# A gated attention kernel whose late parts are moved one or two steps back

### What is the reference?

```python
# q = layernorm(x); k = v = ctx_1024
xg = concat([q, k, v], -1);  ig = xg @ igate_kernel + igate_bias;  fg = xg @ fgate_kernel + fgate_bias
cs = cumsum(log_sigmoid(fg))
log_D = where(ltr, cs - cs.T, -inf) + ig.T
max_log_D = max(log_D, axis=-1);  D = exp(log_D - max_log_D)
C = (q @ k.T / sqrt(DH)) * D
normalizer = maximum(abs(sum(C, -1)), exp(-max_log_D))
h = (C / (normalizer + EPS)) @ v                      # per head
h_norm = (h - mean) * rsqrt(var + 1e-05) * outnorm_scale
x = x + tanh(g_xattn[0]) * h_norm
x = x + tanh(g_ffn[0]) * (layernorm(x) @ sign(weight).T)
```

### What was edited?

The loop now begins at n=3, with three steps written out by hand. In step n the turn and FFN are those of batch n-3 (they were n-2), the final sum that of n-4 (n-3), the roots of the heads and the head norm those of n-2 (n-1). The groups of the chains are batches 0-2, 3-6, 7-10, 11-14, 15; batch 2 is thus in the first group, and a chain's parts lie in three successive steps. The row of maxima is zeroed on all 128 partitions for the first group, and `spread_m` contracts over 128 rows in place of 8. `norm1` is the last work of VectorE's step. One `keep_warm(1)` is gone from the start. At the end, batch 15's residual is computed by VectorE, the FFN results of batches 14 and 15 go to other banks, and the last batch is stored in two halves. Orders of loads, copies and masks follow the new steps.

```diff
-GROUPS = ((0, 2), (2, 6), (6, 10), (10, 14), (14, 16))
+GROUPS = ((0, 3), (3, 7), (7, 11), (11, 15), (15, 16))
...
+        def ps_ffn(n, k):
+            bank = bank_a[0] if n == B - 2 else bank_a[1] if n == B - 1 and k == 0 else bank_f
+            return bank[:, k * H:(k + 1) * H]
...
-            return n + 11
+            return n + 12
         def chain(n, part):
-            return {2: 2, 6: 3, 8: 4}.get(n - part) if n >= 2 else None
+            return {3: 2, 7: 3, 9: 4}.get(n - part)
...
-            nc.gpsimd.memset(zeros[:], 0.0).then_inc(zeros_ready, 1)
+            nc.gpsimd.memset(zeros[:], 0.0)
+            nc.gpsimd.memset(m_row[:, 0], 0.0).then_inc(zeros_ready, 1)
...
+                if n + 4 < B:
+                    centre_v(n + 4)
+                if n + 1 < B:
+                    mask(n + 1, 0)
+                if n - 2 < B - 1:
                     residual_scale(n - 2)
                     residual_add(n - 2)
-                if n + 1 < B:
-                    mask(n + 1, 0)
-                if n + 4 < B:
-                    centre_v(n + 4)
                 if n + 1 < B:
                     mask(n + 1, 2)
...
+            def last_residual(n):
+                dve.wait_ge(hn_done, n + 1)
+                dve.wait_ge(x2_done, n)
+                dve.wait_ge(scale_done, 1)
+                nc.vector.tensor_tensor(hsc[:], hn[:].rearrange("p k h d -> p k (h d)"),
+                                        scale_g[:].unsqueeze(1).to_broadcast([P, NBLK, H]), ALU.mult).then_inc(hsc_done, 1)
+                dve.wait_ge(hsc_done, n + 1)
+                nc.vector.tensor_tensor(X[:, n], hsc[:], X[:, n], ALU.add).then_inc(x2_done, 1)
...
-            for n in range(2, LAST):
-                if has(n - 3):
-                    final(n - 3)
+            head_max(1)
+            head_squares(1)
+            head_z(1)
+            for n in range(3, B + 1):
+                if chain(n, 0) is not None:
+                    gate_bias(chain(n, 0))
                 if has(n):
                     decay(n, 0)
                     decay(n, 1)
+                else:
+                    head_norm(n - 2)
+                final(n - 4) if has(n - 4) else None
+                if has(n):
+                    head_norm(n - 2)
+                if chain(n, 1) is not None:
+                    running_max(chain(n, 1))
                 if n + 9 < B:
                     stats1(n + 9)
+                if n < B:
+                    stats2(n - 3)
                 if has(n):
                     decay(n, 2)
                     decay(n, 3)
-                if has(n - 2):
-                    stats2(n - 2)
                 if chain(n, 0) is not None:
-                    gate_bias(chain(n, 0))
-                if chain(n, 1) is not None:
-                    running_max(chain(n, 1))
+                    log_forget(chain(n, 0))
                 if chain(n, 2) is not None:
                     max_exponent(chain(n, 2))
-                if has(n - 1):
-                    head_max(n - 1)
-                    head_squares(n - 1)
-                    head_z(n - 1)
+                head_max(n - 1)
+                head_squares(n - 1)
+                head_z(n - 1)
                 if n + 9 < B:
                     norm1(n + 9)
-                if chain(n, 0) is not None:
-                    log_forget(chain(n, 0))
-                if has(n - 1):
-                    head_norm(n - 1)
+            stats2(B - 3)
+            head_norm(B - 1)
+            last_residual(B - 1)
+            stats2(B - 2)
+            stats2(B - 1)
+            final(B - 3)
+            final(B - 2)
+            final(B - 1)
...
+            for n in range(3, B + 1):
                 p = n + 8
-                if chain(n - 1, 1) is not None:
-                    copy_cols(chain(n - 1, 1))
+                if chain(n, 1) is not None:
+                    copy_a(chain(n, 1))
                 if n + 1 < B:
                     decay_exp(n + 1, 0)
+                head_rsqrt(n - 2)
                 if has(p):
                     copy_qT(p)
+                if chain(n, 0) is not None:
+                    soft_forget(chain(n, 0))
                 if n + 1 < B:
                     decay_exp(n + 1, 1)
+                if n < B:
+                    copy_x2T(n - 3)
                 if has(p):
                     copy_rows(p)
                 if n + 1 < B:
                     decay_exp(n + 1, 2)
                 if chain(n, 1) is not None:
-                    copy_a(chain(n, 1))
-                if has(n - 2):
-                    copy_x2T(n - 2)
+                    copy_cols(chain(n, 1))
+                if n + 1 < B:
+                    decay_exp(n + 1, 3)
                 if has(p):
                     copy_gates(p)
-                if n + 1 < B:
-                    decay_exp(n + 1, 3)
-                if has(p + 1) or has(n - 2):
-                    row_rsqrt(n + 9, p + 1, n - 2)
-                if chain(n, 0) is not None:
-                    soft_forget(chain(n, 0))
-                if has(n - 1):
-                    head_abs(n - 1)
-                    squares(n - 1)
-                    norm_square(n - 1)
-                    head_rsqrt(n - 1)
+                if n == B:
+                    copy_x2T(n - 3)
+                head_abs(n - 1)
+                squares(n - 1)
+                if n < B:
+                    row_rsqrt(n + 9, p + 1, n - 3)
+                norm_square(n - 1)
                 if chain(n, 2) is not None:
                     exp_floor(chain(n, 2))
+            row_rsqrt(B + 9, -1, B - 3)
+            head_rsqrt(B - 1)
+            copy_x2T(B - 2)
+            row_rsqrt(B + 10, -1, B - 2)
+            copy_x2T(B - 1)
+            row_rsqrt(B + 11, -1, B - 1)
...
             def spread_m(n, h):
                 g, r = place(n)
-                w = rows_of(g)
                 pe.wait_ge(m_done, g + 1)
+                if n == 0:
+                    pe.wait_ge(cols_copied if h else a_copied, 1)
                 if n == 1:
                     pe.wait_ge(gates_copied, 4)
                     pe.wait_ge(qT_copied, 4)
                 elif n == 2:
                     pe.wait_ge(d_done, 8)
                 for v in range(2):
-                    last = nc.tensor.matmul(ps_m(n, h)[:, v, :], ident[0:w, r + h + v:r + h + v + 1].to_broadcast([w, P]),
-                                            m_row[0:w, g], start=True, stop=True)
+                    last = nc.tensor.matmul(ps_m(n, h)[:, v, :], ident[:, r + h + v:r + h + v + 1].to_broadcast([P, P]),
+                                            m_row[:, g], start=True, stop=True)
                 last.then_inc(m_spread, 1)
...
             def ffn(n):
                 pe.wait_ge(x2T_copied, n + 1)
-                pe.wait_ge(gates_copied, min(n + 11, B))
-                need(pe, out_done, 2 * n)
+                pe.wait_ge(gates_copied, min(n + 12, B))
+                need(pe, out_done, 2 * min(n, B - 3))
                 if n == 0:
                     pe.wait_ge(w_done, 1)
                 for k in range(NBLK):
+                    if n == B - 1 and k:
+                        pe.wait_ge(out_done, 2 * (n - 1))
                     for c in range(NCH):
-                        last = nc.tensor.matmul(bank_f[:, k * H:(k + 1) * H], x2T[n % 2][:, c, k * P:(k + 1) * P], w_ffn[:, c, :],
+                        last = nc.tensor.matmul(ps_ffn(n, k), x2T[n % 2][:, c, k * P:(k + 1) * P], w_ffn[:, c, :],
                                                 start=(c == 0), stop=(c == NCH - 1))
-                last.then_inc(ffn_done, 1)
+                    last.then_inc(ffn_done, 1)
...
             turn_gates(0)
-            keep_warm(1)
             gates(1)
...
-            for n in range(2, LAST):
+            turn_gates(10)
+            for n in range(3, B + 1):
                 p = n + 8
                 if has(n):
                     scores(n, 0)
                 if has(p):
                     turn_x(p)
-                if has(n - 1):
-                    values(n - 1, 0)
-                    values(n - 1, 1)
+                values(n - 1, 0)
+                values(n - 1, 1)
+                turn2(n - 3)
                 if has(p):
                     gates(p)
-                if chain(n, 1) is not None:
-                    summed_gates(chain(n, 1))
+                values(n - 1, 2)
                 if has(n):
                     scores(n, 2)
-                if has(n - 2):
-                    turn2(n - 2)
                 if has(p):
                     turn_gates(p)
-                if has(n - 1):
-                    values(n - 1, 2)
-                    values(n - 1, 3)
-                if has(n - 2):
-                    ffn(n - 2)
                 if chain(n, 1) is not None:
                     turn_cols(chain(n, 1))
+                values(n - 1, 3)
+                ffn(n - 3)
+                if chain(n, 0) is not None:
+                    summed_gates(chain(n, 0))
```

(226 more changed lines are left out.)

36 lines of the change are left out of this document (16 added, 20 removed).

### What did one profiled run look like?

One profiled execution on the slowest core, in us unless ns is written; L12 is line 12 of the kernel. 1 busy time (PEld: TensorE's weight loads), 2 busy tenths in 40 slices (PEclk: granted clock), 3 DMA queues, 4 the chain that ended last, 5 costly groups with the idle time before them and its releaser, 6 DMA issues.

```text
span 203.4 us, 3686 instructions
## 1 busy us (share of the span) xinstructions
PE 183.5 (90%) x1196; PEld 144.0 (71%) x1196; DVE 122.4 (60%) x361; ACT 104.5 (51%) x358; POOL 79.8 (39%) x92
## 2 busy tenths in 40 slices
PE   7799899799999999999999999998898898894953
PEld 6456475386778788887887878787687687694641
DVE  1966315191238267978796577787676676663421
ACT  2475543431264376776777675685585475141210
POOL 1023413010315317466383655747646526504130
PEclk9999755555555599999999999999999999998588
DMA  6999800049600006494551526435225221101011
GB/s 174 353 348 361 258 3 0 0 148 347 233 0 0 3 0 179 133 238 166 172 168 42 155 86 180 103 110 155 94 65 155 82 73 56 51 0 52 0 52 52
DMA packets 19842, 24.64 MB, mean 121 GB/s; under 512 B 1336, under 2 KB 18032, under 8 KB 19824
## 3 DMA queue, kind: packets, MB, share of 16 engines
q1 hardware_dynamic: 18592, 23.20, 37.0%
q10 hardware_dynamic: 1232, 1.22, 2.0%
HBM read 20.16 MB, written 4.25 MB: 120 GB/s over the span
## 4 chain that ended last, share of the span: by engine, by line
PE 52%; ACT 18%; DVE 13%; POOL 9%; issue 4%; DMA 2%; POOLq 1%; DVEq 0%
PE bank_x L716 10%; PE bank_a L811 8%; POOL X L291 5%; PE bank_n L796 5%; POOL hsc L286 4%; PE bank_f L845 4%; DVE ssq L386 4%; PE bank_f L745 4%; PE bank_n L828 3%; PE bank_n L827 3%; PE bank_n L826 3%; PE bank_f L752 3%; ACT x2T L618 3%; ACT D L592 3%; ACT sq L602 3%
## 5 line engine op out<-in xcount | busy, mean ns | idle before, releaser
L375 DVE TENSOR_TENSOR D<-bank_a,D 128x384 f32<-128x384 f32 x64 | 32.6, 550 | 27.3 <-PE bank_a L811 27.3
L280 POOL TENSOR_SCALAR_AFFINE_SELECT D<-D 128x512 f32<-128x512 f32 x32 | 20.8, 651 | 48.1 <-ACT D L593 48.1
L811 PE MATMUL bank_a<-QT,KT 64*128 64x256 f32 (+1 forms) x256 | 33.7, 388 | 4.8 <-DVE D L375 4.8
L286 POOL TENSOR_TENSOR hsc<-hn,scale_g 128x512 f32<-128x512 f32 x16 | 20.4, 1275 | 38.9 <-DVE hn L396 38.7
L811 PEld LDWEIGHTS bank_a<-QT,KT 64*128 64x128 f32 x256 | 24.8, 209 | 15.0 <-DVE D L375 6.9
L845 PE MATMUL bank_f<-w_ffn,x2T 128*128 128x256 f32 x128 | 34.5, 417 | 0.7 <-ACT x2T L618 0.7
L845 PEld LDWEIGHTS bank_f<-w_ffn,x2T 128*128 128x128 f32 x128 | 25.1, 206 | 4.1 <-ACT x2T L618 0.9
L827 PE MATMUL bank_n<-V,D 128*128 128x65 f32 x128 | 26.7, 293 | 0.0
L828 PE MATMUL bank_n<-V,D 128*128 128x65 f32 x128 | 26.7, 293 | 0.0
L826 PE MATMUL bank_n<-V,D 128*128 128x65 f32 x128 | 26.4, 291 | 0.0
L592 ACT ACTIVATE D<-m_all,cols 128x256 f32<-128x256 f32 x52 | 26.2, 504 | 0.0
(11 more groups left out here) (111 smaller groups left out, 270.8 us busy)
## 6 DMA issues: line engine op xcount, KB each, us to landing
m_all<-m_scratch SPq DMA_DIRECT2D x13, 512.0 KB, 4.3
X<-in_x SPq DMA_DIRECT2D x16, 256.0 KB, 7.5
ctx_in<-in_ctx SPq DMA_DIRECT2D x16, 256.0 KB, 6.2
out<-X SPq DMA_DIRECT2D x16, 256.0 KB, 2.3
KT<-in_ctxT SPq DMA_DIRECT2D x12, 256.0 KB, 7.7
KT<-in_ctxT ACTq DMA_DIRECT2D x4, 256.0 KB, 6.8
cb<-in_cb SPq DMA_DIRECT2D x1, 448.0 KB, 7.7
ca<-in_ca ACTq DMA_DIRECT2D x1, 171.0 KB, 3.6
```

Of the source, the lines that this page charges most:

```text
L280: nc.gpsimd.affine_select(out=diag, in_=diag, compare_op=ALU.is_ge, fill=0.0, base=0, pattern=[[0, 4], [1, P]], channel_multiplier=-1).the ...
L286: nc.gpsimd.tensor_tensor(hsc[:], hn[:].rearrange("p k h d -> p k (h d)"), scale_g[:].unsqueeze(1).to_broadcast([P, NBLK, H]), ALU.mult).t ...
L375: nc.vector.tensor_tensor(D[n % 3][:, h, 0:DW], bank_a[h % 2][:, 0:DW], D[n % 3][:, h, 0:DW], ALU.mult).then_inc(c_done, 1)
L811: last = nc.tensor.matmul(bank_a[v][:, lo:hi], KT[r, n % NK, h // 2, blk * P:(blk + 1) * P], QT[r, n % NQ, h // 2, blk * P:S], start=True, ...
```

### What were the times without the change?

| | before |
|---|---|
| time, median of 3 runs | 206.08 us (204.55 to 208.59) |
| profiled execution, its time | 205.08 us |
| profiled execution, its span | 203.4 us |
| TensorE busy (matmuls) | 183.5 us, 90% |
| VectorE / ScalarE / GpSimd busy | 122.4 / 104.5 / 79.8 us |
| mean granted TensorE clock | 0.857 |
| chain that ended last, by engine | TensorE 52%, ScalarE 18%, VectorE 13%, GpSimd 9% |

### What was predicted before the run?

TensorE was taken to bound most of the kernel, at half clock from 20 to 70 us, then in a loop through all engines. Terms of 3, 1, 2.5 and 1.1 us, 7.6 off 206.1, gave 198.5 us, range 188 to 205.

### Did it help?

The edit saved 14.4% of the run time.

The kernel after took 176.66 us, the median of 6 runs (175.3 to 184.08), against 206.8 us (204.55 to 208.63, 6 runs) for the kernel before. The ratio is 0.8559, 95% interval 0.8499 to 0.8618, and leaves out executions that took over 1.5% more than the fastest of the same kernel.

What follows compares the result with a forecast made beforehand.

Steps and rivals of the forecast that it cites:

- the open term: TensorE's clock, about 48 us of work at half rate: a 10 us later fall or earlier rise gives some 5 us, unsummed.
- the 7.6 us of the sum: Whole kernel: 3 us late loop, 1 earlier steps, about 2.5 and 1.1 at the end, off 206.1 us.
- What a microsecond of half clock costs: TensorE's half-clock stretch: shifting its fall or rise by 10 us gives some 5 us; 15 us longer costs 7 to 8.
- The slack in the late loop: Late loop after 70 us: one more step of slack takes back four steps of about 0.85 us idle TensorE, put at 3.
- One more microsecond from the earlier steps: Denser steps before the late loop: the same added slack gains 1 us.
- The tail: End of kernel: batch 14's turn and FFN fill a wait, about 2.5 us; VectorE operations replacing GpSimd's take off 1.1 us.
- batch 14's turn and FFN in the wait for batch 15's head: End of kernel, where TensorE idles 2.0 and 2.5 us: this work can now fill the wait, about 2.5 us.
- VectorE's residual: Last chain: two VectorE operations of an estimated 0.7 us each replace GpSimd's 2.55 us, taking off 1.1 us.
- The way to the other side: Half clock begins earlier or lasts about 15 us longer, first steps stall 4 us: 210 us; chance of over 2% slower 0.13.

### Why the forecast had the direction right and the size wrong

The forecast was 198.5 us, range 188 to 205, and 0.68 for a gain of over 2%; measured were 176.66 us, against 206.8 us before. The spans of the profiled executions are 203.4 and 174.9 us; the 28.5 us between them are split up below. "Spreading matmuls" are those that spread the row of maxima over the partitions (`spread_m`): before, they contract over 8 or 16 rows, after, over 128. A "turn" is TensorE's transpose of a batch's tile.

**The main cause is TensorE's clock.** Before, it was halved from 22.5 to 70.2 us and again for some 10 us in the tail; after, only for 6.8 us in the profiled execution. The spans of all executions can be set against their time at half clock, 2 x (1 - mean clock) x span; the lines are least squares, in us of span and us for each us at half clock:

| kernel | spans (us) at mean clock | line through them |
|---|---|---|
| after, 10 executions | 171.5 at 1.000; 173.6, 173.9 at 0.99; 174.9 at 0.98; 182.4 at 0.925; 184.5 at 0.917 (among others) | 172.1 + 0.40 per us |
| after, spreading on 12 rows, 4 | 184.9 at 0.917; 192.2 at 0.883; 196.3 at 0.859; 199.8 at 0.838 | 171.9 + 0.44 per us |
| before, spreading on 128 rows, 4 | 189.2 at 0.939; 190.0 at 0.937; 191.5 at 0.929; 192.3 at 0.924 | 178.1 + 0.49 per us |
| after, batch 15's residual on GpSimd, 4 | 173.7 at 0.99; 176.5 at 0.981; 189.0 and 189.5 at 0.901 | 172.8 + 0.44 per us |
| before, 14 | 199.1 at 0.879 to 207.6 at 0.836 | 180.6 + 0.39 per us, far from its points |

The profiled executions before and after had 58.2 and 7.0 us at half clock. At 0.40 to 0.44 us each, an estimate from these lines, the 51.2 us between them are 20 to 23 of the 28.5 us. Without any half clock the two kernels would stand at about 178 to 181 and 172 us, by the same lines. The first two meet at 172 us, and at a mean clock of 0.917 both have an execution of 184.5 to 184.9 us: the rows of the spreading matmuls act through the clock.

The rows account for about half. With the rows alone added to the kernel before, the span fell by 14.2 us (203.4 to 189.2) and the time at half clock from 58.2 to 23.1 us. From there to the kernel after it is another 14.3 us by order and lags, with 16.1 us less at half clock, which at 0.40 to 0.49 us each are 6 to 8 of the 14.3; the other 6 to 8 us are left for order, lags and tail at full clock.

**The step that failed: the clock was left out of the sum.** The forecast named it as the open term, said that it couldn't tell which way the new rows and order work, put zero into the sum, and gave it "some 5 us". The trace before was enough to ask more of it: TensorE was busy for 5.83 of the 6 us up to 20 us and for all of the next 2.5 us, and lost the clock all the same, and just there the change widens matmuls from 8 rows to 128. What the runs showed in its place: with the rows alone added to the kernel before, the time went from 205.56 to 192.52 us; with the rows alone taken from the kernel after, the clock fell at 23.7 us again and four executions took 186.6 to 201.57 us (median 195.97), where ten of the kernel after took 173.27 to 186.2 us. The range's low end, 188 us, lies 18 us below the time before; less the 7.6 us of the sum, it had room for some 10 us from the clock, half of what came.

The Trainium skill, "TensorE: Matmul & The Clock Gate", section "What's actually happening", says that "the default state is throttled, and activity releases the throttle". In part the traces agree: in the kernel before with only its spreading matmuls widened, the two falls between 35 and 57 us follow stretches with TensorE busy 0.84 and 0.48 of 2 us. The profile's busy time doesn't tell such activity, though: at the fall at 22.5 us TensorE is counted as busy without a gap, and from 54.1 to 70.2 us it was so too and stayed at half clock. The same page, section "LDWEIGHTS (loading the stationary operand)", has the time of a weight load hang on its columns and not its rows; the trace agrees, at full clock a load of 8 rows took 180 ns at the least and one of 128 rows 185 ns. Four spreading matmuls took 1.10 us with 8 rows and 1.13 us with 128, so the full rows cost next to nothing.

**What a microsecond of half clock costs** was taken as 0.5 us; the lines through the executions give 0.39 to 0.49. That part of the slow work lies where TensorE would have waited anyway would explain it, and is argued, not shown.

**The slack in the late loop** was forecast as four steps of 0.85 us, 3 us in all, because idle TensorE waited on the loop through head norm, GpSimd and copy. Measured: from batch 11 on, a step takes 6.84 instead of 7.85 us, 1.0 us each and 4.0 us for four, and TensorE is never idle in one. The rows have no part in it: with them alone widened the loop from batch 3 to 15 took the same 99.90 us as before. Lag and order together removed the wait, as forecast; they weren't run apart.

**One more microsecond from the earlier steps** was wrong in sign. From the scores of batch 4 to those of batch 7 the kernel before took 24.76 us, all of it TensorE work, and the kernel after 27.28 us, with TensorE busy for 26.04. From batch 3 to batch 7 it lost 3.2 us (37.99 for 34.77), and from batch 7 to 11 it won 1.1 us, so the loop as a whole gained only 1.9. Part of the loss is a wait: VectorE, now busy 22.8 of these 27.3 us, had its normalised x ready 0.9 us too late for TensorE once. What makes up the rest wasn't isolated.

**The tail** was forecast as 2.5 us from batch 14's turn and FFN in the wait for batch 15's head, and 1.1 us from VectorE's residual: 3.6 us. Measured were 7.2. Batch 14's FFN did not move into the wait, it lay there before. TensorE in the kernel before (L716 is a turn, L845 an FFN; the idle time before a line is in brackets):

```profile
185.98 0.86 PE L716 MATMUL bank_x<-ca,X 128*128 128x128 f32 x4 [2.82 <-POOL X L291]
...
189.10 3.72 PE L845 MATMUL bank_f<-w_ffn,x2T 128*128 128x256 f32 x8
194.94 0.66 PE L716 MATMUL bank_x<-ca,X 128*128 128x128 f32 x4 [2.12 <-POOL X L291]
```

The FFN of batch 14 ran from 189.10 to 192.82 us, and the residual of batch 15 was waited for until 194.94. What stood on the last chain was batch 14's turn: TensorE waited 2.82 us for its residual, and the second half of batch 15's values came behind it in the list. After, these values come first (L891), then the FFN of batch 13 and only then the turn of batch 14 (L782):

```profile
162.19 0.39 PE L891 MATMUL bank_n<-V,D 128*128 128x65 f32 x2
162.41 1.95 PE L910 MATMUL bank_f<-w_ffn,x2T 128*128 128x256 f32 x8
164.19 0.60 PE L782 MATMUL bank_x<-ca,X 128*128 128x128 f32 x4
```

The wait and the turn off the chain are about 3.5 us, an estimate from these lines; no run put this order back alone. The residual is worth 0.73 us, measured by putting it back on GpSimd. The clock, absent from this term as well, is worth about 3 us: on the last chain before, the second half of the values of batch 15 took 2.5 us at half clock and the last FFN 3.6 us, where they take 1.3 and 2.0 us after.

**Sum.** The estimate of 7.6 us for lag, order and tail stands against 6 to 9 us between the lines at full clock. That they agree is in part luck: the loop gave 1.9 us where 4 were put down, and the tail without its clock about 4.4 us where 3.6 were. The 20 to 23 us of the clock were missing.

**The way to the other side**, 210 us by a longer stretch at half clock, didn't happen; with the spreading matmuls on few rows the half-clock stretch was longer (23.7 to 88 us in the new order), but that kernel still took 201.57 us at most.

### What carries over to other kernels?

Where the granted clock is halved while the profile shows TensorE fully busy, look at the tiles: matmuls on 8 or 12 of 128 rows took as long as those on 128, and with the latter the clock was not lost at 22.5 us, worth 13 us in the kernel before. Padding the contraction with zeroed partitions is cheap (one memset and a wider slice). It does not protect against a later fall: the wait of 1.6 us near 43 us is the next thing to look at in the kernel after. Price the clock as a term with a size before anything else, here about 0.4 to 0.5 us for each microsecond at half rate, and compare kernels at equal mean clock: a change of 1 us can't be seen in medians that differ in it.

### What did the runs show of the hardware that was not expected?

**Zeros count.** The added rows, 112 to 120 of the 128, hold zeros, and the clock was held past 22.5 us all the same: here the rows that the tile covers made the difference, whatever the numbers in them.

**Return of the clock is a matter of the run.** With one and the same kernel (spreading on 12 rows) the mean clock was 0.838 to 0.917, the span 199.8 to 184.9 us. In the kernel before, the spreading matmuls had ended by 54 us and TensorE was still at half clock, with no idle time, until 70.2 us. In the kernel with 12 rows they had ended by 43.1 us, and the half clock lasted until 88 us. With full rows and batch 15's residual on GpSimd it lasted from 44.6 to 71.9 us, TensorE busy for 26.9 of these 27.3 us; the same early work, with the same pause of 1.6 us ahead of it, cost 6.8 us of half clock in another execution and none in a third. So few rows are not needed for a long stretch, and what starts and ends one after the pause is open.

**VectorE waits inside an operation for GpSimd.** The small operation on `absd` and `floor`, 128x8, took 0.15 us at the least and 0.59 us in the mean (0.27 before). GpSimd and then VectorE in late steps of the kernel after, from the timeline:

```profile
143.75 1.26 POOL L302 TENSOR_TENSOR X<-hsc,X 128x512 f32<-128x512 f32 x1
...
150.59 1.27 POOL L302 TENSOR_TENSOR X<-hsc,X 128x512 f32<-128x512 f32 x1
```

```profile
144.34 0.70 DVE L397 SCALAR_TENSOR_TENSOR nmax<-absd,floor 128x8 f32<-128x8 f32 x1
151.18 0.70 DVE L397 SCALAR_TENSOR_TENSOR nmax<-absd,floor 128x8 f32<-128x8 f32 x1
```

It starts in the middle of GpSimd's addition and ends 0.03 and 0.02 us after it (145.04 after 145.01, 151.88 after 151.86). Of its 16 executions in the kernel after, the 12 that took over 0.2 us all ended so, 0.01 to 0.03 us after a GpSimd operation; the four others, which began with no GpSimd operation running, took 0.15 to 0.17 us. The new order puts the residual beside it in each late step; in the kernel before it met only the end of a mask (both over at 157.37 us) and took 0.33 us. The Trainium skill, "GPSIMD Engine Reference", section "Specifications", has the two engines share their SBUF interfaces, with contention for VectorE operations with two SBUF inputs, which this one is; the trace agrees. VectorE's busy time rose from 122.4 to 134.2 us, 5.1 us of it in this operation. On the last chain it is 0.71 us long, beside GpSimd's addition for batch 14.
